# A four-layer recurrent and attention kernel: one setup block, the skip term on VectorE, and log decays spread by GpSimd

## The chip, the cores and the metric

The kernel runs on all 8 NeuronCores of one Trainium2 chip. Each core works on one batch element (of eight), with its own copy of the weights, and no core talks to another. The metric is the device time of the slowest core in microseconds, the median over several executions. A core has five engines with instruction queues of their own that meet only at semaphores: TensorE (matrix products), VectorE, ScalarE, GpSimd, and SyncE (SP), which here only issues DMAs.

## The reference

Four layers follow one another on a 128-wide residual stream. Layer 0 is a state space recurrence with feedback, and a mixture of 8 experts whose result gates it. At each time step:

```python
xBC = silu(xBC_t + y_prev @ W_rxbc.T)          # the output of the step before feeds back
dtr = silu(dt_t + y_prev @ W_rdt.T)
dt = softplus(dtr + dt_bias); dA = exp(dt * A)  # 4 heads of 64 channels
state = state * dA + dt * x_h * B               # 64 x 128 per head
y = (state * C).sum(-1) + D_param * x_h         # D_param * x_h is the skip term
g = y * silu(z_t)
yn = g * rsqrt(mean(g * g) + EPS) * norm_w
```

Layer 1 is an attention and a coupling net of three cycles, layer 2 an attention with 16 experts, layer 3 an attention with a gated relative position bias and a feed-forward net. The feed-forward matrices of layer 3 are butterfly products: the up and the down matrix (512 wide) are each put through 9 stages, each of which mixes pairs of rows at distance 1, 2, 4, ... 256 with coefficients of their own. Seven of these distances stay within a block of 128 rows, two go across blocks.

## The kernel before, in words

A core has 512 tokens, kept as 128 features by 512 tokens (`P` = 128, `TOK` = 512), in 4 chunks of 128. The recurrence is solved by sweeps: a sweep computes all 512 steps in chunked form from the feedback of the sweep before. There are 2 sweeps in bfloat16 and 5 in float32 in one block (`recurrence`), with the units of the expert mixture set into TensorE's order at fixed places and in fixed numbers (`FILL`: head, cross, own, tail, after). More sweeps run only if a flag says that the last one still moved; with this data they don't.

The program is a row of blocks (`stage`). Within a block each engine runs its list in the order written; between blocks all engines meet. The recurrence is preceded by three such blocks:

- `first_norm` loads x0, `centre`, `ident` and seven tensors for the butterfly, and normalizes x0.
- `prepare_stage` makes the feed-forward matrices of layer 3. For each of 7 inner stages, two sides (up, down) and 4 blocks, ScalarE scales a permutation matrix (`mats`, L1873), TensorE multiplies it with the block (L1857), and VectorE adds the block's own part from PSUM (L1900): 56 of each. The stages across blocks run on VectorE alone (L1882, L1885), first for the down side, last for the up side, whose result TensorE transposes (L1860) and VectorE copies (L1909). The bias rows of layer 3 are two matmuls at its start (L1848), copied out (L1894) and stored to DRAM. SP issues the loads of mixer and experts here.
- `mixer_setup` projects x (L241, L249), copies the projections on ScalarE (L273, L274), runs the causal convolution in 12 taps on VectorE (L334), picks the expert of each token (L305 to L323), scales weights, builds `d_diag`, a diagonal matrix of the skip coefficients (L297), and makes the hidden inputs of four experts (L344).

In a sweep, TensorE makes exp(cumulative log decays) for the inter-chunk part with one matmul for each head (L579: a 64-column weight, the head's log decay broadcast, against the triangular `upto`), then the products of the own chunk (L595) on top of the skip term (L589, `d_diag` times x, two matmuls of 64 columns for a pair of heads), and the part from the states (L604). VectorE scales the latter (L855), adds both (L859) and gates (L861). ScalarE squares (L729), TensorE sums squares (L611), ScalarE makes the reciprocal root (L732, L734), VectorE applies it and feeds back (L866 to L872). GpSimd makes `lda_upto`, 4 products of 128 by 512 (L650), and in sweep 0 multiplies the expert inputs (L632). ScalarE's order has its table loads in it.

Layer 1 begins with small matmuls, while VectorE has three small scalings (L1147 to L1149) and GpSimd clears the stacks of the later attentions with 8 memsets (L1285); TensorE's twist is L1014.

## Time and profile before

| what | value |
|---|---|
| median of 3 runs | 517.05 us (516.81 to 521.53) |
| the profiled execution | 517.59 us |
| span of its slowest core (of 8: 511.2 to 515.8) | 515.8 us |
| TensorE busy, share of the span | 431.9 us, 84% |
| VectorE | 332.5 us, 64% |
| ScalarE | 297.5 us, 58% |
| GpSimd | 171.8 us, 33% |
| first norm and butterfly | 0 to 38.5 us |
| mixer setup | 38.5 to 59.8 us |
| sweeps and mixture | 59.8 to 278.5 us |
| layer 1 | 281.7 to 325 us |
| layers 2 and 3 | 325 us to the end |

The profile is of one execution, and of its slowest core. Times count from the first instruction of that core. In the rows below, PE is TensorE's matmuls, PEld its weight loads, DVE VectorE, ACT ScalarE, POOL GpSimd, and L579 is line 579 of the kernel. A float32 matmul shows as two records. A matmul's end is modelled and overlaps the next one, so the start of the next says how long it really held the engine. The clock is that granted to TensorE, 1.00 for full speed. The number in square brackets is the idle time of the engine ahead of the instruction, with what ended it.

### The profile page before, as it was taken

Reading aid. Unit: us, or ns where it says so; the run is one execution under the profiler, and the core shown is the slowest. Engines: PE = TensorE matmul, PEld = TensorE weight load, DVE = VectorE, ACT = ScalarE, POOL = GpSimd, SP = SyncE. Lnnn points to the kernel's source line nnn. Section 1 sums busy time; section 2 is a strip of 40 time slices with the busy share of each in tenths; the row PEclk is TensorE's granted clock in tenths of the full one; section 3 lists DMA queues with packets and bytes.
Section 4 is the critical chain, followed back from the end, with each engine's and each line's share of the span. In section 5 each row is a group of like instructions: output and inputs, shape, how many; then the busy total and the mean of one; then the engine's idle time right before and its main releaser. Section 6 shows DMA issues by size and latency. Waiting matters only on the chain. (4 is left out here: it accounts for less than half of the span.)

```text
span 515.8 us, 8530 instructions; the slowest of 8 cores (511.2 to 515.8 us)
## 1 busy us (share of the span) xinstructions
PE 431.9 (84%) x2866; PEld 250.6 (49%) x2866; DVE 332.5 (64%) x899; ACT 297.5 (58%) x689; POOL 171.8 (33%) x178
## 2 busy tenths in 40 slices
PE   4949187699998999999992777899999868799993
PEld 1844133334645555464641445444666343577772
DVE  1986586564737576684854155457888144899983
ACT  4925772625427161533525255648999255899992
POOL 0002193302004050330503900161750013799950
PEclk9986677889999999999997798699999988999997
DMA  5860404910000000000000774066200003600000
GB/s 131 205 224 0 166 1 124 268 35 0 2 1 1 1 0 1 0 2 0 1 1 6 194 233 143 24 159 147 69 18 1 1 15 93 139 2 3 1 4 20
DMA packets 14883, 31.41 MB, mean 61 GB/s; under 512 B 4740, under 2 KB 9172, under 8 KB 14036
## 3 DMA queue, kind: packets, MB, share of 16 engines
q1 hardware_dynamic: 14836, 30.81, 21.9%
q8 instruction: 26, 0.43, 0.4%
q14 instruction: 21, 0.17, 0.1%
HBM read 28.84 MB, written 1.97 MB: 60 GB/s over the span
## 5 line engine op out<-in xcount | busy, mean ns | idle before, releaser
L1431 ACT ACTIVATE l_sc<-l_sc,l_nmax 128x512 f32<-128x512 f32 (+3 forms) x128 | 81.1, 637 | 6.5 <-DVE l_nmax L1496 6.2
L1496 DVE CUSTOM_DVE_ANT_0 l_sc<-bank,l_gb 128x512 f32<-128x512 f32 (+3 forms) x128 | 71.5, 582 | 7.8 <-PE bank L1373 7.0
L1380 PE MATMUL bank<-ident,l_sc 128*128 128x128 f32 x416 | 69.3, 280 | 5.4 <-ACT l_sc L1431 4.2
L1464 POOL TENSOR_TENSOR l_gb<-l_position_bias,l_gate 128x512 f32<-128x512 f32 x56 | 58.0, 1062 | 8.5 <-DVE l_nmax L1496 8.5
L1380 PEld LDWEIGHTS bank<-ident,l_sc 128*128 128x128 f32 x416 | 47.7, 140 | 26.8 <-ACT l_sc L1431 23.4
L650 POOL TENSOR_TENSOR l_lda_upto<-l_upto,l_lda 128x512 f32<-128x512 f32 x20 | 20.2, 1039 | 117.2 <-DVE l_lda L795 117.2
L1373 PE MATMUL bank<-k_stack,q_stack 96*128 96x512 bf16 (+3 forms) x128 | 42.6, 343 | 1.0 <-DMA k_stack<-l_parts_dram_k 1.0
L1360 DVE COPY l_PT<-bank 128x512 f32<-128x512 f32 (+3 forms) x64 | 37.4, 585 | 3.4 <-PE bank L1380 3.0
L476 PE MATMUL bank<-l_xe,l_position_bias 128*128 128x512 f32 x64 | 34.5, 674 | 0.3 <-POOL l_xe L632 0.3
L729 ACT ACTIVATE l_t<-l_g 128x512 f32<-128x512 f32 (+1 forms) x14 | 8.8, 629 | 44.0 <-DVE l_g L861 44.0
L1358 ACT ACTIVATE l_PT<-bank 128x512 f32<-128x512 f32 (+3 forms) x64 | 32.1, 502 | 0.0
L1390 PE MATMUL bank<-l_PT,l_vm 128*32 128x128 f32 x832 | 29.3, 276 | 1.8 <-DVE l_PT L1360 1.8
L484 PE MATMUL bank<-l_position_bias 128*128 128x512 f32 x64 | 29.7, 599 | 0.0
L1274 POOL MEMSET l_vm<- 128x2048 f32 x2 | 3.6, 1810 | 70.2 <-POOLq L43 70.2
L1431 ACT ACTIVATION_READ_ACCUMULATOR l_sc<-l_sc,l_nmax 128x1 f32 x128 | 24.9, 194 | 0.0
L510 PE MATMUL bank<-l_Yb,l_w_r 128*128 128x512 bf16 x104 | 24.4, 379 | 0.0
L1390 PEld LDWEIGHTS bank<-l_PT,l_vm 128*32 128x32 f32 x832 | 20.8, 109 | 7.1 <-ACT l_PT L1358 4.2
L538 PE MATMUL bank<-l_lda_upto,l_after 128*128 128x512 f32 x40 | 20.3, 627 | 2.3 <-POOL l_lda_upto L650 2.0
L839 DVE TENSOR_TENSOR l_GM<-l_decay,l_Gm 128x512 f32<-128x512 f32 (+1 forms) x28 | 22.2, 793 | 0.0
L1453 POOL TENSOR_TENSOR l_gb<-w_rel,w_slope 128x512 f32<-128x512 f32 x16 | 16.2, 1040 | 14.8 <-DVE l_nmax L1496 14.8
L476 PEld LDWEIGHTS bank<-l_xe,l_position_bias 128*128 128x128 f32 x64 | 12.9, 212 | 14.9 <-issue 13.3
L868 DVE TENSOR_TENSOR l_g<-l_g,l_rs 128x512 f32<-128x512 f32 x10 | 6.9, 687 | 20.3 <-ACT l_rs L734 20.3
(394 smaller groups left out, 920.0 us busy)
## 6 DMA issues: line engine op xcount, KB each, us to landing
l_position_bias<-l_bias_rows_dram SPq DMA_DIRECT2D x16, 448.0 KB, 5.6
l_position_bias<-in_w SPq DMA_DIRECT2D x2, 2048.0 KB
l_xe<-moe_pick SPq DMA_DIRECT2D x1, 2048.0 KB, 8.9
l_position_bias<-moe_coef SPq DMA_DIRECT2D x1, 2048.0 KB, 11.0
l_share<-l_share_dram SPq DMA_DIRECT2D x4, 512.0 KB, 6.0
q_stack<-l_parts_dram_q SPq DMA_DIRECT2D x2, 864.0 KB
k_stack<-l_parts_dram_k SPq DMA_DIRECT2D x6, 288.0 KB
l_parts_dram_q<-l_parts SPq DMA_DIRECT2D x6, 128.0 KB, 1.7
```

The source lines that it names most:

```text
L476: pe.matmul(bank[:, :], w["w1"][:, e, f * P:(f + 1) * P], w["xe"][:, e, :], start=(e == 0), stop=False)
L484: last = pe.matmul(ps[UP_BANKS[e % 2]][:, :], w["w2"][:, e, f, :], w["h"][:, f, :], start=(f == 0), stop=(f == FT - 1))
L510: last = pe.matmul(ps[n][:, :], w_r[:, part, h, p * P:(p + 1) * P], Yb[:, h, 0:TOK], start=(h == 0 and part == 0), stop=(h == 1 and part = ...
L839: dve.tensor_tensor(GM[:, c, :, :], decay[:, c, :, :], Gm[:, c, :][:, None, :].to_broadcast([P, NHM, P]), ALU.mult).then_inc(s["GM_done"], 1)
L1358: engine.activation(dst, src, ACT.Copy).then_inc(s["act_copied"], 1)
L1360: engine.tensor_copy(dst, src).then_inc(s[copier(n) + "_copied"], 1)
L1373: pe.matmul(ps[SCORE_BANKS[n % NBUF]][:, 0:k], stacks[0][:, g, c, i * P:(i + 1) * P], stacks[1][:, g, c, 0:k], start=True, stop=True).then ...
L1380: last = pe.transpose(ps[TURN_BANKS[n % NTURN]][:, j * P:(j + 1) * P], sc[:, n % RING_TILES, j * P:(j + 1) * P], mem["ident"][:, :])
L1390: last = pe.matmul(ps[OUT_BANK][cols, i * P:(i + 1) * P], vm[:, g, j, cols], PT[:, m % 2, c, j, :], start=False, stop=(g == GROUPS - 1 and ...
L1431: act.activation(sc[:, n % RING_TILES, 0:k], sc[:, n % RING_TILES, 0:k], ACT.Exp, scale=-1.0, bias=nmax[:, n:n + 1], accum_out=rsum[:, i, ...
L1464: pool.tensor_tensor(t["gb"][:, n % n_gate, :], bias(h, i), gate[:, i, h:h + 1].to_broadcast([P, NT]), ALU.mult).then_inc(s["pool_gated"], 1)
L1496: dve.tensor_tensor_reduce(sc[:, n % RING_TILES, 0:k], mem["ps"][SCORE_BANKS[n % NBUF]][:, 0:k], b, 1.0, 3e38, ALU.add, ALU.min, nmax[:, n ...
```

## The change

- **One setup block.** `first_norm`, `prepare_stage` and `mixer_setup` become one `setup_stage`, in which each engine's list interleaves norm, butterfly and mixer setup. The butterfly's groups of 4 blocks (14 groups, up and down by turns) use 3 banks in turn in place of 8. ScalarE makes the up side's matrices, GpSimd the down side's. Loads are reordered, and each part waits for its own loads. The bias row matmuls and the store of the bias rows go to the end of the block. Hidden inputs of experts 0 to 3 go from VectorE to ScalarE.
- **The up side's two stages across** move to the start of layer 1, with its transposes, the copy of `w_up` and `hbias`. Until then the up side lies in the space of `l2_wd`, layer 2's down projection weights, whose load is therefore issued in layer 1, after the bias loads, and waited for in layer 2.
- **The skip term.** `d_diag` and its matmuls go; VectorE computes x times `d_skip` plus the state part, in one instruction for each half, ahead of the sum.
- **Log decays.** GpSimd copies the 12 log decays of chunks 1 to 3 to 64 columns each (`lda_rep`); a matmul then has a weight of 128 columns for two heads, 6 for 12.
- **More sweeps**: the loop of 3 and its second check are gone; one loop remains for data that has not settled.

```diff
 def recurrence, TensorE
                 need(pe, "dtx_done", k, CK)
+                need(pe, "rep_done", k, 1)
                 for j in range(2):
                     for c in range(1, CK):
-                        for i in range(2):
-                            head = c * NHM + 2 * j + i
-                            last = pe.matmul(ps[2 + j][HF * i:HF * (i + 1), chunk(c)], lda[:, head:head + 1].to_broadcast([P, HF]), m["upto"][:, :], ...)
+                        heads = slice((c - 1) * NHM + 2 * j, (c - 1) * NHM + 2 * j + 2)
+                        last = pe.matmul(ps[2 + j][:, chunk(c)], m["lda_rep"][:, heads, :].rearrange("p h f -> p (h f)"), m["upto"][:, :], ...)
...
                 def own_chunks(j):
                     need(pe, "decay_done", k, 3 + j)
-                    for h in (2 * j, 2 * j + 1):
-                        half = slice(HF * (h % 2), HF * (h % 2 + 1))
-                        pe.matmul(ps[j][half, :], m["d_diag"][:, j, half], av[:, X_T[j], :], start=True, stop=False, skip_group_check=True)
 GpSimd, after lda_upto
+                pool.tensor_copy(m["lda_rep"][:, :, :], m["lda"][:, NHM:][:, :, None].to_broadcast([P, HN - NHM, HF])).then_inc(s["rep_done"], 1)
 VectorE, after t_mul
+                for j in range(2):
+                    need(dve, "t_mul", k, j + 1)
+                    dve.scalar_tensor_tensor(g[:, j, :], av[:, X_T[j], :], m["d_skip"][:, j:j + 1], E[:, j, :], ALU.mult, ALU.add).then_inc(s["skip_done"], 1)
                 for j in range(2):
                     need(dve, "intra_mm", k, j + 1)
-                    dve.tensor_tensor(g[:, j, :], E[:, j, :], ps[j][:, :], ALU.add).then_inc(s["t_add"], 1)
+                    need(dve, "skip_done", k, j + 1)
+                    dve.tensor_tensor(g[:, j, :], g[:, j, :], ps[j][:, :], ALU.add).then_inc(s["t_add"], 1)
```

The new block, by engine, cut to its order (mix, move and make_mats take a group g of 4 blocks: even up, odd down; `need` stands for a wait):

```diff
+ SP:     x0, centre, coef, down, swap, up, first loads of the mixture, w_in, conv_w, conv_b, ident,
+         vec, w_r, w_rdt, w_out, w_dt, dt_bias, A_log, upto, after, rel_embed, onehot, expert weights;
+         need pick_done: store pick, wait, spread it to xe; need ct_done: store coef;
+         need row_done 2: store the bias rows, wait until they are stored
+ GpSimd: memsets; make_mats 1, 3; w_rdt in parts; make_mats 5; starting weights; make_mats 7, 9, 11, 13; memset E
+ TensorE: norm; mix 0; mean of x; expert affinities; mix 1; project 0, 1; mix 2; mean of squares; need oh: transpose picks;
+         project 2; mix 3; project 3; mix 4; project 4; mix 5; project 5; need coef_done: transpose coefficients;
+         mix 6; dt projections; mix 7 to 13; need z_done 1: the two bias row matmuls
+ ScalarE: norm; make_mats 0, 2; square; exp; projected 0, 1; make_mats 4; Ln, Exp; pick; projected 2, 3; make_mats 6;
+         exp of A_log; need ct_mm: coefficients; make_mats 8; w_r in bfloat16; make_mats 10; hidden inputs 0 to 3;
+         make_mats 12; table load; the two gates (z_done); the two copies of bias rows (row_done); table load
+ VectorE: across down (16 instructions); norm; move 0; x minus mean; routing (9 instructions); move 1; taps 0 of pair 0, 1;
+         move 2; taps 1, 2; xh; move 3; d_skip, scaling of w_r and w_out; taps 0 of pair 2, 3; move 4; taps 1, 2;
+         move 5; a_neg; move 6; dt_raw; move 7 to 13
+ mix: pe.wait_ge(s["moved"], n - len(BUTTERFLY_BANKS) + 1) ahead of block n from the fourth on
```

```diff
 layer 1, VectorE, after the three small scalings
+            across(dve, s, "across", 0, up_coef, 0, 1, f["up_inner"], t["up_tmp"], P + 1)
+            dve.wait_ge(s["across"], FT3)
+            across(dve, s, "across", 1, up_coef, 1, 2, t["up_tmp"], f["up_inner"], P + 1)
+            dve.wait_ge(s["across"], 2 * FT3)
+            dve.tensor_tensor(f["hbias"][:, :], f["up_inner"][:, :, P], W["l3_ubias"][:, :], ALU.add).then_inc(s["up_read"], 1)
             dve.tensor_scalar(qT[:, :], ps[q_bank][:, :], -P ** -0.5, None, ALU.mult)
+            dve.wait_ge(s["up_turned"], 1)
+            dve.tensor_copy(f["w_up"][:, :], ps[v_bank][:, :]).then_inc(s["up_done"], 1)
 layer 1, TensorE, between layer(0, 1) and twisted(0)
+            pe.wait_ge(s["across"], 2 * FT3)
+            for b in range(FT3):
+                last = pe.transpose(ps[v_bank][:, b * P:(b + 1) * P], f["up_inner"][:, b, 0:P], mem["ident"][:, :])
...
+            pe.wait_ge(s["up_done"], 1)          # ahead of the v matmuls
 layer 1, SP, after the bias loads
+            sp.wait_ge(s["up_done"], 1)
+            sp.wait_ge(s["up_read"], 1)
+            lent_load(sp)
```

`across` is one stage across blocks: four `tensor_scalar` of 128 by 128 or 129 (own part), then four `scalar_tensor_tensor` (the far block's part added).

## Rows read from the trace of the kernel before

**Rows 1.** Busy time of each engine in three stretches; instructions in brackets, TensorE clock, DMA.

```profile
0.00:38.50 38.50, 24.44 (x128) 19.17 (x128) 25.79 (x94) 21.33 (x63) 1.05 (x8) 0.95 0.72 187
38.50:59.80 21.30, 14.28 (x40) 7.63 (x40) 15.21 (x35) 12.85 (x21) 3.34 (x17) 0.66 0.15 49
119.00:278.50 159.50, 149.35 (x819) 81.48 (x817) 101.28 (x225) 68.89 (x126) 37.85 (x36) 0.99 0.00 1
```

**Rows 2.** Costliest groups of the page and of 0 to 59.8 us: busy, mean ns, idle.

```profile
L650 POOL TENSOR_TENSOR l_lda_upto<-l_upto,l_lda 128x512 f32<-128x512 f32 x20 | 20.2, 1039 | 117.2 <-DVE l_lda L795 117.2
...
L1873 ACT ACTIVATE l_GM<-l_act,l_coef 128x128 f32<-128x128 f32 x56 | 17.6, 389 | 2.4 <-DMA l_E<-in_bucket_onehot 2.2
```

**Rows 3.** Timeline of the setup: start us, us, engine, line, operation, count, idle before.

```profile
29.07 1.11 DVE L1900 SCALAR_TENSOR_TENSOR l_rs<-l_rs,l_coef,bank 128x128 f32<-128x128 f32 x4
...
32.18 0.86 DVE L1882 TENSOR_SCALAR l_S<-l_g,l_coef 128x129 f32<-128x129 f32 x4
32.96 1.13 DVE L1885 SCALAR_TENSOR_TENSOR l_S<-l_g,l_coef,l_S 128x129 f32<-128x129 f32 x4
...
44.11 0.60 ACT L273 ACTIVATE l_decay<-bank 128x512 f32<-128x512 f32 x1 [0.41 <-PE bank L241]
44.60 0.77 ACT L274 ACTIVATE l_pin<-bank,l_conv_b,l_conv_w 128x512 f32<-128x512 f32 x1
...
47.22 3.40 DVE L334 SCALAR_TENSOR_TENSOR l_pin<-l_decay,l_conv_w,l_pin 128x512 f32<-128x512 f32 x5 [0.95 <-ACT l_pin L274]
...
59.84 0.22 ACT L689 ACTIVATE l_dt_abs<-l_dt_raw 128x16 f32<-128x16 f32 x1 [2.04 <-PEq L43]
```

**Rows 4.** First ten microseconds by halves, and stores of 128 KB with us to landing.

```profile
0.00:5.00 5.00, 0.70 (x2) 0.63 (x3) 0.00 (x0) 1.28 (x1) 1.05 (x8) 1.00 0.60 98
5.00:10.00 5.00, 3.11 (x8) 1.61 (x6) 0.85 (x2) 2.48 (x6) 0.00 (x0) 1.00 0.79 217
...
l_parts_dram_q<-l_parts SPq DMA_DIRECT2D x6, 128.0 KB, 1.7
```

**Rows 5.** Timeline of GpSimd and of VectorE at the start of the mixer setup.

```profile
38.73 0.31 POOL L220 MEMSET l_E<- 128x256 f32 x1
...
38.62 0.51 DVE L297 TENSOR_SCALAR l_d_diag<-ident,l_vec 128x128 f32<-128x128 f32 x1 [0.66 <-PEq L43]
38.82 0.57 DVE L298 TENSOR_SCALAR l_position_bias<-l_position_bias,l_vec 128x512 f32<-128x512 f32 x1
```

**Rows 6.** Timeline of the fourth sweep of float32, TensorE and then ScalarE and TensorE.

```profile
223.43 1.53 PE L579 MATMUL bank<-l_upto,l_lda 128*64 128x128 f32 x24 [0.62 <-DVE l_dtx L822]
...
225.52 1.08 PE L589 MATMUL bank<-l_act,l_d_diag 128*64 128x512 f32 x4
...
227.54 1.60 PE L604 MATMUL bank<-l_act,l_S 128*128 128x128 f32 x12
...
232.96 0.63 ACT L729 ACTIVATE l_t<-l_g 128x512 f32<-128x512 f32 x1 [0.69 <-DVE l_g L861]
...
233.63 1.88 PE L611 MATMUL bank<-l_t,ones 128*128 128x512 f32 x4
```

**Rows 7.** Timeline of TensorE at the end of sweep 1.

```profile
115.57 0.39 PE L611 MATMUL bank<-l_t,l_start_ones 128*128 128x512 bf16 x1 [0.87 <-ACT l_t L729]
```

**Rows 8.** Timeline of GpSimd and of VectorE in sweep 0.

```profile
76.82 1.71 POOL L632 TENSOR_TENSOR l_xe<-l_xe,ln_sq 128x512 f32<-128x512 f32 x1
...
77.33 1.48 DVE L834 TENSOR_TENSOR l_S<-l_S,l_small 128x256 bf16<-128x256 bf16 x1
```

**Rows 9.** Timeline of the start of layer 1: GpSimd, VectorE, TensorE.

```profile
281.74 1.80 POOL L1285 MEMSET q_stack<- 32x2048 bf16 x1 [1.68 <-POOLq L43]
...
282.83 0.73 DVE L1147 TENSOR_SCALAR l_half<-w_cvec 128x2 f32<-128x2 f32 x1
...
286.54 2.07 PE L1008 MATMUL bank<-xa,w_cn_w 128*128 128x256 f32 x4 [9.97 <-issue]
...
291.39 1.13 PE L1014 MATMUL bank<-xa,w_twist 128*128 128x512 f32 x2
```

495 lines of the change are left out of this document (264 added, 231 removed).

## The prediction

> **What bounds the kernel now.** I read the busy times by stretch first [rows 1]. There the reader is to see the first norm and the butterfly, together 38.5 us, and the mixer setup, 21.3 us. VectorE is busy for 25.8 of the one and 15.2 of the other, and no engine fills either: they wait for each other by turns, and in the second at a granted clock of 0.66. In the five full sweeps (119 to 278.5 us) TensorE is busy for 149 of 159.5 us, and there a queue of fixed order holds both the sweep's matmuls and the mixture's. Then the costliest groups of the page [rows 2] and the timeline of the setup [rows 3] for prices, one full sweep [rows 6], and the start of layer 1 [rows 9], where the diff puts work that stood in the setup. The recurrence begins when ScalarE's first small activation runs, at 59.84 us [rows 3].
>
> **Part 1, one setup block.** The loads are issued in the order x0, centre, coef, down, swap, up. The queue moved 217 GB/s in the second five microseconds and 0.49 MB (98 GB/s) in the first [rows 4]; centre, x0, coef and down are 0.70 MB, so the down side can start at 6.0 us, swap (0.46 MB) is in at 8.1 and up at 9.3. I lay the instructions in program order on each engine with the durations of [rows 2, 3].
> - VectorE: across the down side, 16 instructions, 4.0 us (four TENSOR_SCALARs take 0.86, four multiply-adds 1.13, twice each), plus about 1.0 us behind GpSimd's first eight matrices: 6.0 to 11.1. Norm output to 11.9 (9.5 before). Up blocks, 1.08 for four (1.11 in the row, and the next four overlap its end): to 13.0. Mean subtracted and routing chain, 3.0 us as before: to 16.0. Second butterfly group to 17.1.
> - TensorE has queued that second group ahead of the first two projections, and its fourth block needs a bank that VectorE frees only after the routing chain. So the projections run from 16.6 to 18.3, and ScalarE's copies of them (0.60 and 0.77 us, overlapped 1.26) end at 18.8 and 20.1. VectorE waits 1.7 us for the first; the third group ends at 21.9, four taps (0.67 us each: five took 3.40) at 24.6, xh at 25.3, fourth group at 26.4, weights scaled at 28.0.
> - Again a group stands ahead of project(3): copied out at 28.1. Taps and groups 4 to 5 follow to 34.3. TensorE has project(5), the coefficient transposes and group 6 in its way: VectorE waits 1.0 us, group 6 ends at 36.5, the dt projections cost 0.8, and groups 7 to 13 (7 x 1.08 = 7.6 us) end at 44.9.
> - ScalarE makes 28 matrices in place of 56 (17.6 us for 56 [rows 2], 0.32 each), GpSimd the other 28 at about 0.3 (a quarter of the 1.04 us of a 512-wide product, and a little [rows 2]). ScalarE also gets hidden inputs 0 to 3 (0.7 us each, as its copy with scale and bias of that width, 0.77 less the overlap), a table load (1.28 us) and the gates after its last matrices: the first gate is done at 45.4.
> - What was hidden now ends the block: the two bias row matmuls (512 columns, 0.86 us each as the two of the mean square, 1.88 for both [rows 6]) wait for that gate, then 0.6 us of copy, the store (issue 0.4 us, and 1.7 as the stores of the parts [rows 4]) and the wait of SP for it, 49.9. Barrier 0.7: the recurrence starts at 50.6 in place of 59.84, **9.2 us less**. Bounds: of VectorE's 41.0 us to 59.8 [rows 1] 8.9 leave the block (the up side across and its copy 4.9, hidden inputs 1.9, row copies 1.3, diagonals 0.8); 6.0 + 32.1 + a tail of 5.7 make 43.8 us with no waits (16.0 less); with 4 us more, if TensorE runs the projections and small matmuls at half clock as it did from 38.5 on (granted clock 0.66 [rows 1]), 54.6 (5.2 less).
> The removed third block and the inner loop of 3 sweeps are not run in this data's path; I give them nothing, since the branch around them is taken in either kernel.
>
> **Part 2, the sweeps.** One full sweep [rows 6]: the 24 records of the log-decay matmuls take 1.53 us (1.46 until the next begins), 12 matmuls of 64 columns in the time of six: the two halves already ran side by side. Six full-width ones cost the same, less at most 0.1 us, and GpSimd's copy of 768 columns (at most 1.5 us, by the 1.04 us of a 512-wide product [rows 2], and taken as 1.0 since it reads one operand) ends over 1 us ahead of its use. The skip matmuls cost TensorE 0.91 us twice (1.08 less the overlap with the next). The first pair stands ahead of the own-chunk products, which end when VectorE's last decay product is there: gone, the inter matmuls start at 227.4, not 227.54. The second pair only lets the mixture fill start 0.91 us earlier. VectorE gets two multiply-adds, 1.35 us (0.67 each as the taps [rows 3]), exactly between inter_mm and the sum. Its last g is done at 232.93, just ahead of the square; now 232.93 + 1.35 - 0.15 = 234.13. ScalarE's square ends 0.66 us later, 234.8, and the second mean-square matmul, which began at 234.49 (0.86 after the first), must wait for it: **+0.35 us** a sweep, 1.7 us in five. TensorE's saved 1.8 us turns into idle time, since its fills are fixed in number.
> Sweep 1 is already bound by VectorE there (0.87 us of wait for ScalarE's square [rows 7]): 1.35 less 0.7 us of bf16 matmuls ahead of it, +0.7. Sweep 0: GpSimd multiplies expert inputs right after the log decays, and VectorE's products of two SBUF tiles each wait for one of GpSimd's (a 128x256 one took 1.48 us, ending 0.28 after the product that it waited for [rows 8]). The copy of 1.0 us is ahead of all of them: +1.0, and +0.5 by the skip. **Together +3.9 us.** Low end: +0.5, if the skip hides under a late matmul; high end +6, if every sweep pays like sweep 1 (1.0).
>
> **Part 3, layer 1.** 16 instructions across, hbias and the copy of w_up come onto VectorE, four transposes onto TensorE ahead of the twist, which waits for all 16. VectorE's three small scalings are done at 283.6 us, while TensorE's first matmul starts at 286.54 and the twist at 291.39 [rows 9]. Cover is thus 7.8 us for 4.1. But GpSimd clears the stacks there, 8 memsets of 1.77 us to 295.8, and a TENSOR_SCALAR of 128x2 took 0.73 us, to 283.56, where the first memset, 1.80 us from 281.74, had ended at 283.54. The same shows in the old setup: a 128x128 one took 0.51 us beside a memset, ending 0.09 us after it, against 0.86 for four elsewhere; its successor began 0.2 us behind it, while it was held [rows 5]. Eight of the sixteen are of that kind. If two pass between two memsets, the sixteen end at 293.5; TensorE is late by 2.1, with 0.5 us of transposes: **+2.7 us**. Low end 0.6 (none wait, the transposes remain), high end +7.8 (one passes between two memsets, across ends at 298.6). I take the middle because of that successor.
> The Trainium skill, page "SBUF — State Buffer", section "Who interferes with whom", says that a VectorE instruction in a mode that uses both ports and a GpSimd instruction exclude each other for a whole instruction, and that one with two SBUF inputs minds only a GpSimd instruction that reads. By the first half the eight are held and by the second the multiply-adds are not, which is the count used above; without that rule the term would be its low end.
> The down projection weights of layer 2 (576 KB) are loaded after layer 1's bias loads, done near 312 us; they have until the last matmuls of layer 2, so nothing.
>
> **Sum.** -9.2 + 3.9 + 2.7 = -2.6 us. The profiled execution took 517.59 us (span 515.8 and 1.8 around it), so 515.0; the median of the runs shown is 0.5 us under it: **514.4 us**. About 1%, 5.2 us, is what a measurement of this kernel can tell from no change; this is within it (511.9 to 522.2).
>
> **Rivals.**
> - *The setup packs tighter and layer 1 hides the rest.* For: TensorE's clock was 0.95 over the first 38.5 us [rows 1], and the loads keep ahead. Against: the in-order stalls above. -12 + 3.5 + 0.6 = -8: 509. Chance 0.30.
> - *TensorE is the bound of the sweeps.* For: 149 of 159.5 us busy. Then 1.8 us a full sweep come off: -9.2 - 9 + 2.7 = -15.5: 501.5. Against: [rows 6], where the square would come too late. Chance 0.07. [...]
> - *Slower, by one lock.* Each stack memset lets one VectorE instruction through, so layer 1's TensorE stands at the transposes from 291.9 to 298.6 us with scores, gates and the first coupling behind it: +7.8; with sweeps at +5 and setup only 6 less, +6.8: 523.9. It decides once across ends after 297 us. Chance 0.13.
> - *The log-decay matmuls really halve* (0.7 us a sweep): VectorE's decay products still end later, so not a microsecond changes; it has no chance of its own.
>
> **Numbers.** Forecast 0.50, with its own range 511 to 518.5. With the rivals at 0.30, 0.07 and 0.13: faster by over 1% 0.38 (the first two, and the forecast's lowest edge), within 0.50, slower 0.12. Range 504 to 522: it leaves out most of the second rival and of the slower one.
>
> **What would show it.** First small activation of the recurrence near 50.6 us, with SP's wait for the bias store as the block's last event; VectorE waits ahead of the first tap; TensorE idle ahead of the second mean-square matmul in each full sweep, which gets 0.35 us longer; the log-decay matmuls still 1.3 to 1.5 us; across in layer 1 stretched to about 10 us with instructions that end with a memset, and TensorE idle ahead of the transposes. I am wrong if the setup ends under 47 or over 54 us, if a full sweep gets shorter, or if the TENSOR_SCALARs in layer 1 run at 0.22 us.

## The result, and the profile after

The changed kernel takes 530.5 us (median of 10 runs, 528.3 to 535.2), the kernel before 517.3 beside it: ratio 1.024, 95% interval 1.020 to 1.028. It is slower by 13 us; I had forecast 514.4 with 0.12 on slower. The profiled execution took 530.96 us. In some executions of every kernel here, the one before included, the cores of one die or of both show a lower granted clock and take some 8 us longer; a time below that comes mostly from such executions is marked (low clock), and there I read the marks and the spans of the other cores.

The page of the changed kernel, its first lines and two groups of its fifth part (the form of [rows 2]):

```profile
span 528.9 us, 8294 instructions; the slowest of 8 cores (523.1 to 528.9 us)
...
L803 POOL TENSOR_TENSOR l_lda_upto<-l_upto,l_lda 128x512 f32<-128x512 f32 x20 | 20.2, 1040 | 118.2 <-DVE l_lda L949 118.2
...
L236 POOL TENSOR_TENSOR l_GM<-l_act,l_coef 128x128 f32<-128x128 f32 x28 | 12.0, 452 | 31.5 <-PE bank L247 23.1
```

No single group of the page grew by 13 us, so the time has to be looked for by stages. Three marks stand in every kernel: the first small activation of the recurrence, ScalarE's gate at its end (the tanh of the mixture's output), and the tanh of the coupling gate in layer 1. Each number is the median over the eight cores of one profiled execution, in us:

| kernel | first mark | from there to the gate | gate to coupling gate |
|---|---|---|---|
| before | 59.2 | 211.3 | 23.4 |
| changed | 59.6 | 218.4 | 25.8 |
| forecast of the change | -9.2 | +3.9 | +2.7 |
| measured | +0.4 | +7.1 | +2.4, and +2.1 behind it |

Behind the coupling gate the changed kernel needs 222.6 us to its end and the kernel before 220.5. These are medians over the cores and add up to 12.0; between the slowest core of either kernel the same four stretches grew by 0.9, 7.1, 3.1 and 2.0, and that is the 13.1 us. The first two terms were too good, the first by far the most. The third nearly fits up to the coupling gate, but only as the sum of two misses, as the experiments show.

**The setup.** The timeline of VectorE in the changed kernel, slowest core, in the form of [rows 3]:

```profile
8.83 0.88 DVE L197 TENSOR_SCALAR l_S<-l_rs,l_coef 128x128 f32<-128x128 f32 x4 [8.83 <-DMA l_rs<-in_l_down]
...
13.73 0.74 DVE L78 TENSOR_TENSOR xa<-bank,ln_rs 128x256 f32<-128x256 f32 x2
...
17.39 0.69 DVE L456 TENSOR_TENSOR ln_xc<-xa,bank 128x512 f32<-128x512 f32 x1 [1.36 <-PE bank L335]
...
25.49 0.75 DVE L442 SCALAR_TENSOR_TENSOR l_pin<-l_decay,l_conv_w,l_pin 128x512 f32<-128x512 f32 x1 [2.81 <-ACT l_pin L383]
...
43.91 1.64 DVE L255 SCALAR_TENSOR_TENSOR l_g<-l_g,l_coef,bank 128x129 f32<-128x129 f32 x4 [1.96 <-PE bank L247]
...
47.66 1.29 DVE L255 SCALAR_TENSOR_TENSOR l_g<-l_g,l_coef,bank 128x129 f32<-128x129 f32 x4
48.87 1.28 DVE L255 SCALAR_TENSOR_TENSOR l_rs<-l_rs,l_coef,bank 128x128 f32<-128x128 f32 x4
...
54.02 1.29 DVE L255 SCALAR_TENSOR_TENSOR l_w_down<-l_rs,l_coef,bank 128x128 f32<-128x128 f32 x4
```

The reader is to see three things. The down side is there at 8.83 us, not at 6.0 (7.0 to 8.8 on the eight cores). Each idle time in brackets is small, but they add up: 9.3 us between 8.8 and 55.3, where I had laid in 2.7. And a group of four moves comes every 1.21 us where nothing is between (47.66 to 48.87), not every 1.08: 1.8 us over fourteen groups. 2.8 + 6.6 + 1.8 makes 11.2; the last move ended 10.4 us later than forecast (55.3 against 44.9). The tail behind it, 5.5 us to the recurrence, was forecast at 5.7. GpSimd's 28 matrices cost 0.43 us each (12.0 us in the page's line), where I had taken 0.3.

**Layer 1.** VectorE and TensorE of the changed kernel, and its stretches of 290 to 310 us (the columns are those of [rows 1]):

```profile
291.12 0.73 DVE L1312 TENSOR_SCALAR l_half<-w_cvec 128x2 f32<-128x2 f32 x1
...
291.31 2.56 DVE L197 TENSOR_SCALAR l_up_tmp<-w_l_wd,w_up_across 128x129 f32<-128x129 f32 x4
293.79 1.12 DVE L200 SCALAR_TENSOR_TENSOR l_up_tmp<-w_l_wd,w_up_across,l_up_tmp 128x129 f32<-128x129 f32 x4
294.95 2.70 DVE L197 TENSOR_SCALAR w_l_wd<-l_up_tmp,w_up_across 128x129 f32<-128x129 f32 x4
...
290.38 2.07 PE L1168 MATMUL bank<-xa,w_cn_w 128*128 128x256 f32 x4 [5.74 <-issue]
...
298.76 1.11 PE L1206 MATMUL bank<-ident,w_l_wd 128*128 128x128 f32 x4 [3.31 <-DVE w_l_wd L200]
299.67 1.91 PE L1174 MATMUL bank<-xa,w_twist 128*128 128x512 f32 x2
...
290.00:300.00 10.00, 6.31 (x17) 3.84 (x18) 9.01 (x23) 3.39 (x6) 9.98 (x6) 0.67 0.71 187
300.00:310.00 10.00, 10.00 (x24) 4.58 (x23) 2.51 (x5) 1.92 (x5) 4.64 (x3) 0.50 0.81 183
```

Four TENSOR_SCALARs take 2.56 and 2.70 us, four multiply-adds of the same width 1.12. Between them the memsets of GpSimd end at 291.82, 293.72, 295.61 and 297.51 us, and the last TENSOR_SCALARs end in pairs just behind: at 291.91 and 291.98, 293.81 and 293.87, 295.70 and 295.76, 297.59 and 297.66, two for each memset. TensorE stands for 3.31 us ahead of the transposes (2.96 to 3.39 on the eight cores), and then works at the lower clock: granted 0.50, that is 1.2 GHz, the twist at 1.91 us on every core where the kernel before had 1.13 [rows 9]. How long it stays there differs: to 313 us and beyond on cores 0, 5 and 7 and to 304.7 on core 2, while on the other four it is back at 1.00 by 298.6 to 300.8 us. And it begins layer 1 after 5.74 us of idle time, not 9.97 [rows 9].

### The profile page after: what moved, and what is told of

Read it like the earlier page. It is cut to its first block and busy times, and to the rows that moved or that the text cites. A ratio compares the mean times of both kernels' runs of the same rounds, so it can differ in the third digit from the quotient of the medians.

```text
span 528.9 us, 8294 instructions; the slowest of 8 cores (523.1 to 528.9 us)
## 1 busy us (share of the span) xinstructions
PE 434.5 (82%) x2746; PEld 251.7 (48%) x2746; DVE 345.2 (65%) x906; ACT 292.8 (55%) x667; POOL 189.0 (36%) x212
## 5 line engine op out<-in xcount | busy, mean ns | idle before, releaser
L803 POOL TENSOR_TENSOR l_lda_upto<-l_upto,l_lda 128x512 f32<-128x512 f32 x20 | 20.2, 1040 | 118.2 <-DVE l_lda L949 118.2
L1556 PEld LDWEIGHTS bank<-ident,l_sc 128*128 128x128 f32 x416 | 47.7, 140 | 26.8 <-ACT l_sc L1607 23.5
L993 DVE TENSOR_TENSOR l_GM<-l_decay,l_Gm 128x512 f32<-128x512 f32 (+1 forms) x28 | 25.0, 892 | 0.0
L748 PE MATMUL bank<-l_GM,l_dtx 128*64 128x128 f32 (+1 forms) x192 | 16.7, 290 | 8.8 <-DVE l_GM L993 8.8
L236 POOL TENSOR_TENSOR l_GM<-l_act,l_coef 128x128 f32<-128x128 f32 x28 | 12.0, 452 | 31.5 <-PE bank L247 23.1
```

Source lines behind the costliest of these rows:

```text
L993: dve.tensor_tensor(GM[:, c, :, :], decay[:, c, :, :], Gm[:, c, :][:, None, :].to_broadcast([P, NHM, P]), ALU.mult).then_inc(s["GM_done"], 1)
L1556: last = pe.transpose(ps[TURN_BANKS[n % NTURN]][:, j * P:(j + 1) * P], sc[:, n % RING_TILES, j * P:(j + 1) * P], mem["ident"][:, :])
```

## Experiments on the sweeps

My theory after the result: the two edits cost 7 us by themselves, most of the surplus over my 3.9 from GpSimd. Rival: the skip term, by the idle times and the clock of TensorE. The first kernel is the kernel before with both edits, the second with the skip term alone:

```
+ dve.scalar_tensor_tensor(g[:, j, :], av[:, X_T[j], :], m["d_skip"][:, j:j + 1], E[:, j, :], ALU.mult, ALU.add)
- pe.matmul(ps[j][half, :], m["d_diag"][:, j, half], av[:, X_T[j], :], start=True, stop=False, ...)
  (only in the first:)
+ pool.tensor_copy(m["lda_rep"][:, :, :], m["lda"][:, NHM:][:, :, None].to_broadcast([P, HN - NHM, HF]))
```

> The kernel before, with the two edits of the sweeps and nothing else of the change: the skip term on VectorE, the log decays spread by GpSimd. The sweeps of the changed kernel, from the first one's start to the gate of layer 1, are 7.1 us longer than before's in the profiles (279.24 - 60.78 against 271.24 - 59.84). Theory A, that all of this is the work of the two edits: the gate comes 6 to 8 us later than before's, and the time is 5 to 8 us above the kernel before (ratio 1.010 to 1.016), with the second product of an expert's sum and VectorE's first product of the sweep beside each other at 1.4 us in place of 0.7 in sweeps 4 to 6. Theory B, my forecast's size of +3.9: ratio 1.006 to 1.009. Theory C, that the sweeps were longer because of what the new setup block left behind (other start of the clock, loads still in flight): ratio 1.000 to 1.004.

> The kernel before with the skip term added on VectorE and the matmuls of the diagonal taken out, the log decays as before. If the gate's delay in the sweeps comes mostly from GpSimd being 0.82 us later with the experts' sums in sweeps 4 to 6 (theory A of the run before), this kernel is only 2 to 3.5 us slower than the kernel before (ratio 1.004 to 1.007): VectorE gets two instructions of 0.70 us each sweep, of which some 0.35 lie on the path. If the missing matmuls of the diagonal cost as much (TensorE now waits for each of VectorE's products, and the clock falls), it is 4 to 7 us slower (1.008 to 1.014), and the run with both edits is hardly slower than this one.

Measured: 523.0 us with both edits (ratio 1.012, 1.008 to 1.016), 520.7 with the skip term alone (1.007, 1.004 to 1.009). The sweeps take 217.1 us (216.6 to 219.0) and 214.8 us (214.7 to 215.1) where the kernel before takes 211.3. So the skip term is 3.5 us, and the spread 2.3 us more. In the first, theory A held; in the second, 3.7 us in time and 3.5 in the sweeps are at the upper edge of its 2 to 3.5.

The skip term costs the same in every full sweep: 0.50 to 0.52 us, with 1.0 us in the first two sweeps together (medians over the cores). TensorE's timeline shows where, in the last sweep of the changed kernel (slowest core):

```profile
270.12 1.13 PE L764 MATMUL bank<-l_t,ones 128*128 128x512 f32 x2 [0.62 <-ACT l_t L883]
271.44 1.12 PE L764 MATMUL bank<-l_t,ones 128*128 128x512 f32 x2 [0.20 <-ACT l_t L883]
```

Both mean-square matmuls wait for ScalarE's square now; in the kernel before, all four records ran without a wait [rows 6]. With the skip term alone the two waits are the same, 0.62 and 0.20 us.

What the spread does stands in the last sweep. GpSimd's and VectorE's timeline, first with the skip term alone, then with both edits (core 0 of each):

```profile
252.20 1.26 POOL L642 TENSOR_TENSOR l_gff<-l_gff,ln_rs 128x512 f32<-128x512 f32 x1
...
253.63 0.68 DVE L837 TENSOR_TENSOR l_GM<-l_decay,l_Gm 128x512 f32<-128x512 f32 x1
254.56 0.69 DVE L837 TENSOR_TENSOR l_GM<-l_decay,l_Gm 128x512 f32<-128x512 f32 x1
```

```profile
250.90 0.82 POOL L649 COPY l_lda_rep<-l_lda 128x768 f32<-128x768 f32 x1
...
255.19 1.27 POOL L641 TENSOR_TENSOR l_gff<-l_gff,ln_rs 128x512 f32<-128x512 f32 x1
...
255.57 1.44 DVE L837 TENSOR_TENSOR l_GM<-l_decay,l_Gm 128x512 f32<-128x512 f32 x1
257.26 0.68 DVE L837 TENSOR_TENSOR l_GM<-l_decay,l_Gm 128x512 f32<-128x512 f32 x1
```

In the first the second expert's sum ends at 253.46, 0.17 us ahead of VectorE's first decay product. GpSimd's copy of 0.82 us takes that margin away: the sum ends at 256.46, in the product, which takes 1.44 us, and TensorE's own-chunk products wait for it. By sweeps, both edits against the skip term alone (medians over the cores): +0.7 us in the first two together, nothing in sweep 2, -0.3 in sweep 3, and +0.5 in each of sweeps 4 to 6, where the sums of the experts run. That makes 1.9 us. The rest is TensorE's clock: on four of the eight cores one or two of the late sweeps take 1.0 to 1.2 us longer, and these have a granted clock of 0.94 or 0.95, all others from sweep 2 on 1.00. In the changed kernel every core has one such sweep; in the kernel before and with the skip term alone no core has one.

If the copy's place on GpSimd is the cause, the copy is free on an engine where nothing of VectorE's waits behind it, which the third kernel tries:

```
- pool.tensor_copy(m["lda_rep"][...], m["lda"][...])          (behind lda_upto)
+ act.activation(m["lda_rep"][...], m["lda"][...], ACT.Copy)   (behind the last decay)
```

> The kernel before with both edits of the sweeps, but the log decays are spread by ScalarE behind its last decay (it waits 1.7 us there), so that GpSimd does in the sweeps what it did before the change. The skip term alone took the sweeps from 211.3 to 214.8 us, both edits to 216.7 to 219. Theory A, the second edit costs 2 to 4 us only since GpSimd's products and the experts' sums come 0.8 us later and beside VectorE's products: the sweeps take 214.5 to 215.2 us, as with the skip term alone. Theory B, it is the matmuls and TensorE's wait for the spread: 216.5 us or more; a copy of 768 columns on ScalarE is some 0.8 to 0.9 us and could itself hold up the log-decay matmuls by 0.3 us a sweep, which would be 2 us.

Measured: the copy takes 0.83 us on ScalarE, and on six cores the sweeps take 214.7 to 214.8 us, those of the skip term alone; on two they take 216.3 and 216.4, the difference lying in the first two sweeps, and from sweep 2 on all eight cores match the skip term alone within 0.03 us a sweep. No late sweep is at a lower clock. The 24 decay products of sweeps 1 to 6 are back from 778 to 680 ns. (Time 530.0 us, low clock; the kernel before took 524.6 beside it, low clock too.) The matmuls and their wait are not the cost.

## Experiments on layer 1

One edit in the changed kernel:

```
  def _(pool):
+     pool.wait_ge(s["across"], 2 * FT3)
      clear_stacks(pool, stacks, range(0, 8))
```

> The changed kernel, but GpSimd clears the stacks of layer 1 only after VectorE has brought the up weights across. Theory A: the 128x129 TENSOR_SCALARs of that work are held up by the memsets (eight of them in 5.3 us where each costs about 0.3 us alone), so they come down to about 0.3 us each, the work takes some 3.5 us in place of 7.4, TensorE does its transposes 3.5 to 4 us earlier, and the time falls by 3 to 6 us against the changed kernel (ratio to the kernel before 1.012 to 1.018 in place of 1.024), more than the 3.9 if the clock does not fall behind the wait. Theory B: the instructions are slow for another reason (their own form, the table loads, the loads of the bias): they keep their length and the time stays within 1 us of the changed kernel. Theory C: the late memsets get in the way of what comes after (the coupling's products on VectorE, the stacks' loads), and what was won is lost again: within 1 us though the eight are short.

Measured: 521.1 us, ratio 1.009 (1.006 to 1.012), 9.4 us less than the changed kernel. VectorE's and TensorE's timeline of this kernel (slowest core):

```profile
289.10 0.86 DVE L197 TENSOR_SCALAR l_up_tmp<-w_l_wd,w_up_across 128x129 f32<-128x129 f32 x4
289.88 1.13 DVE L200 SCALAR_TENSOR_TENSOR l_up_tmp<-w_l_wd,w_up_across,l_up_tmp 128x129 f32<-128x129 f32 x4
291.05 0.87 DVE L197 TENSOR_SCALAR w_l_wd<-l_up_tmp,w_up_across 128x129 f32<-128x129 f32 x4
...
294.00 0.66 PE L1207 MATMUL bank<-ident,w_l_wd 128*128 128x128 f32 x4
294.49 1.02 PE L1175 MATMUL bank<-xa,w_twist 128*128 128x512 f32 x2
```

The eight instructions are down from 5.3 to 1.7 us with the work unchanged, and the multiply-adds, which were never held, stay at 1.13. There is no idle time ahead of the transposes, and the twist takes 1.02 us. From gate to coupling gate it is now 20.2 us in place of 25.8. The twist is at 1.02 us on all eight cores here, and was at 1.91 or 1.92 on all eight of the changed kernel. So the lock cost 3.5 us of VectorE and 3.0 to 3.4 of TensorE, and with the lower clock behind that gap 5.6 us up to the coupling gate and 2.0 behind it (220.6 us, from 222.6). The clock's part differs from core to core: in the changed kernel gate to coupling gate is 26.8 us on the four cores where the clock stays low longest, 24.7 on two and 23.9 and 23.8 on the last two, so 3.6 to 6.6 us more than the 20.2 here. The 9.4 us are more than the 3 to 6 that theory A had; some 1.5 of them lie ahead of the gate, where nothing was changed, and are the spread between executions.

The second thing in layer 1 was the idle time of TensorE ahead of its first matmul. I had given nothing to the branch behind the recurrence. One edit in the kernel before:

```
- with nc.Fori(0, MORE_SWEEPS): recurrence(nc, mem, [m], out)
- settled = nc.values_load(...); with nc.If(settled < 1): ... with nc.Fori(0, TOK - SWEEPS - MORE_SWEEPS): recurrence(...)
+ with nc.Fori(0, TOK - SWEEPS): recurrence(nc, mem, [m], out)
```

> The kernel before with one edit: behind the recurrence, where it branches over a loop of 3 sweeps, a second test and a loop of the rest, there is now one loop of all of them under one test, as in the changed kernel. None of it is run with this data, and I gave it nothing in the forecast. Theory A, the code that is jumped over costs time: from TensorE's last work before the branch to its first matmul in layer 1 it is idle for 9.0 to 10.0 us in the kernel before and 5.5 to 6.0 in the changed one, so this kernel's idle time falls to about 5.8 us and its time by 3.5 to 4 us (ratio 0.992 to 0.994). Theory B, the idle time came down by something else in the changed kernel (loads, the store's place, what VectorE does): it stays at 9 to 10 us and the ratio at 1.000.

Measured: 522.3 us beside 525.8 (both low clock; ratio 0.995, 0.990 to 1.000), and from gate to coupling gate 19.8 us on each of the eight cores, where the kernel before has 23.2 to 23.7. First matmul and first reduction of layer 1, kernel before with one test:

```profile
281.01 2.08 PE L1002 MATMUL bank<-xa,w_cn_w 128*128 128x256 f32 x4 [5.52 <-issue]
...
281.14 0.69 DVE L1139 TENSOR_REDUCE l_gm<-xa 128x1 f32<-128x512 f32 x1 [3.92 <-issue]
```

Both engines start together; in the kernel before the same reduction of VectorE starts at 282.23, and TensorE's matmul 4.3 us behind it [rows 9]. TensorE's idle time is 5.5 to 5.7 us on the eight cores, 9.0 to 10.0 in the kernel before. So the change had a gain of 3.6 us that I had not seen. It also took away a cover: TensorE now needs the transposed weights that much earlier. What ends this idle time is looked at below, with the last three kernels.

## Experiments on the setup

Three kernels, each the changed one with other orders. The first one writes the norm's output on VectorE ahead of the down side:

```
+ norm_on_vector(dve, s, mem, xn, NORM_BANKS)
  dve.wait_ge(s["down_loaded"], 32)
  across(dve, ...)
  across(dve, ...)
- norm_on_vector(dve, s, mem, xn, NORM_BANKS)
```

> The changed kernel, but VectorE writes the first norm's output ahead of bringing the down weights across (it was made to wait for these loads and their eight and eight instructions, till 13.7 us, though the statistics were there by about 10). Theory A, a late start of one in-order chain moves all that is behind it: the routing, the projections and the first tap start some 3 to 4 us earlier, and the recurrence's first instruction, at 60.8 in the changed kernel, comes at 57 to 58; the time falls by 2.5 to 4 us. Theory B, the 14 groups of moves on VectorE and their three banks are the bound and only swap places with the routing: the recurrence starts within 1 us of 60.8.

Measured: 531.1 us, first mark 59.7: theory A fell. The norm's output was there at 9.58 in place of 14.47, and the mean was subtracted at 17.55 in place of 17.39. TensorE's timeline of this kernel shows why:

```profile
10.11 0.94 PE L247 MATMUL bank<-l_g,l_GM 128*128 128x129 f32 x6 [1.94 <-DMA l_g<-in_l_up]
15.04 0.77 PE L247 MATMUL bank<-l_g,l_GM 128*128 128x129 f32 x2 [4.00 <-DVE l_g L255]
15.61 1.91 PE L335 MATMUL bank<-xa,ones_mean 128*128 128x512 f32 x2
```

The mean's matmul stands in TensorE's queue behind the first butterfly group, whose fourth block waits for a bank that VectorE frees after both steps across. Moving one engine's instruction was no use while the other's queue kept the old order. So the next kernel changes both queues, and the loads (ScalarE and GpSimd also make the matrices of groups 4 and 5 later):

```
  VectorE: norm; across step 1; mean, routing; across step 2; move 0; tap 0; move 1; taps 1, 2; move 2; xh; move 3; ...
  TensorE: norm; mean; affinities; project 0, 1; mix 0; mean square; pick; mix 1; project 2, 3; mix 2; coefficients; mix 3, 4; ...
  SyncE:   up side behind w_in instead of ahead of it
```

The third kernel keeps the order of the changed one and takes the bias rows out of the block's end:

```
  TensorE: bias row 0 ahead of mix 7, bias row 1 behind mix 10, instead of both behind mix 13
  SyncE:   no wait for the store of the rows; ScalarE waits for it in sweep 2
```

> The changed kernel with another order of the setup block and no instruction more or less: on VectorE norm output, the first step across of the down side, mean and routing, the second step across, then groups and taps in turn; on TensorE mean, affinities and the first two projections ahead of the first butterfly group; the first projections' weights loaded ahead of the up side. Writing the norm's output first alone moved nothing, since TensorE had the first group's fourth block, which waits for VectorE, ahead of the mean. Theory A, the block is late by stalls of queues in fixed order (VectorE stood 9.7 us of the 47 from 8.4 to 55.3 and TensorE waited seven times for a block's matrix or bank): the recurrence starts at 54 to 57 in place of 60.8, the time falls by 4 to 7 us. Theory B, the 14 groups in turn between three banks bound it (1.21 to 1.29 us a group, eight of them back to back at the end): the stalls move elsewhere, the recurrence starts within 1.5 us of 60.8.

> The changed kernel, but the two bias rows are worked out in the middle of the setup block (bank of the mean, behind the transposes of the coefficients), copied into memory that is free until sweep 2, and the block's end no longer waits for their store (the wait moves to ScalarE ahead of its first use of that memory, sweep 2). In the changed kernel the last move ends at 55.3 us and the recurrence starts at 60.8: row matmuls to 56.8, copies to 57.4, store and its wait to 59.2 or so, barrier. Theory A, this tail is a chain of its own: the recurrence starts at 57 to 58 and the time falls by 3 to 4 us. Theory B, the table loads on ScalarE (1.28 us, twice) and the end of the block are the tail whatever the rows do: the recurrence starts at 59 to 60 and the time falls by 1 to 2 us. Theory C, the rows cost in the middle what they cost at the end: no change.

Measured: with the other order the first mark is at 52.4 (50.6 to 55.0), 7.2 us earlier, and with the rows early and no wait at the end at 57.0 (55.9 to 58.5), 2.6 us earlier. The times are 530.0 and 535.3 us (low clock, as the 525.8 of the kernel before beside them). The other cores of the first are at 516.2 to 520.6, in the changed kernel at 523.1 to 528.9, and its one execution that is not low clock took 522.2 us. Theory A held for the order. For the tail the 2.6 us lie between A (3 to 4) and B (1 to 2), but they are the difference of two things. From the end of the last move to the first mark it is 1.5 us on each of the eight cores, where the changed kernel has 5.5: the rows, their copies and their store were 4.0 us of the tail, and the table loads, which are still there, were not (B fell). The last move, though, ends 1.4 us later (55.5 against 54.1, medians): the rows cost something in the middle too, as theory C had it. On the core that starts last, VectorE waits 1.03 us for the group that stands behind the second row's matmul.

## All together

The other order, the early rows, late clearing, one test, and the two edits of the sweeps undone; then one step on, with ScalarE making the diagonals and scaled weights where it waits, and TensorE's small matmuls in its bank waits:

```
- dve.tensor_scalar(w_raw[:, h, :], w_raw[:, h, :], vec[:, 2 + h:3 + h], None, ALU.mult)      (and w_out, d_diag)
+ act.activation(w_raw[:, h, :], w_raw[:, h, :], ACT.Copy, scale=vec[:, 2 + h:3 + h])
  TensorE: ... mix 3; project 4; dt; bias row 0; mix 4; project 5; bias row 1; mix 5 to 13
```

> Everything that the runs so far speak for, together: the changed kernel's setup block in the order of the run with another order, its bias rows early and no wait at its end, the matrices of the skip term and the log-decay matmuls as in the kernel before, the stacks cleared behind the work of VectorE in layer 1, one test behind the recurrence. By the changed kernel's 530.5 less 9.4 (stacks), less 6.0 (sweeps), less 3 to 4 (rows) and less 4 to 7 (order): 504 to 508, ratio 0.975 to 0.983. If order and rows are worth nothing (theory B of both): 515, ratio 0.996.

> The kernel with everything that the runs speak for, one step on: in its setup block VectorE stood still for only 4.9 us between 7.6 and 47.5 us, and 2.3 of them were the two bias row matmuls ahead of a group on TensorE. Here TensorE does the last two projections, the dt matmuls and both bias rows where it waits for banks anyway (it was idle for 4.1 us around the third to fifth group), and the diagonals and the scaled weights (2.1 us of VectorE) are made by ScalarE, which waits there for the statistics. Theory A, VectorE's own work is now the length of the block: the recurrence starts 3 to 4.5 us earlier, at a median of 45.5 to 47 over the cores in place of 49.8, and the kernel is 3 to 4 us faster than the one before it. Theory B, the eight last groups back to back wait for GpSimd's and ScalarE's matrices, whatever is ahead of them: 1 us or less.

Measured: first marks 49.8 and 45.8 (45.2 to 46.3), sweeps 211.1 and 210.9. The first took 520.8 us (low clock), and in its profiled execution, 515.5 us, its cores are at 502.7 to 506.6 and one at 513.5; the second took 507.8 us (median of 4), with cores at 497.8 to 502.7. In the two executions of the second that are not low clock it took 504.8 and 504.9 us, where the kernel before took 516.5 and 517.7 in two such beside it: 12 us, 2.4% faster than before (two executions of either, so no interval), 25 us faster than the change. VectorE's timeline of the second kernel:

```profile
12.48 0.67 DVE L465 TENSOR_TENSOR ln_xc<-xa,bank 128x512 f32<-128x512 f32 x1
...
18.24 1.41 DVE L454 SCALAR_TENSOR_TENSOR l_pin<-l_decay,l_conv_w,l_pin 128x512 f32<-128x512 f32 x2
...
29.33 1.30 DVE L255 SCALAR_TENSOR_TENSOR l_g<-l_g,l_coef,bank 128x129 f32<-128x129 f32 x4 [1.34 <-PE bank L247]
...
43.40 1.29 DVE L255 SCALAR_TENSOR_TENSOR l_w_down<-l_rs,l_coef,bank 128x128 f32<-128x128 f32 x4
```

The first tap is at 18.2 us, not 25.5, and only one idle time of over half a microsecond is left from 9 to 44.7 us. The last move ends at 44.7 us: my 44.9, in an order of the queues that the change did not have.

TensorE was late into layer 1 here again, though there is one test. Three more kernels, on the second one: the code of the kernel before behind the recurrence; the bias loads later; padding in the code that is jumped over.

```
  (1) two tests and two loops, as in the kernel before
  (2) + sp.wait_ge(s["q_mm"], 1)     ahead of bias_loads(sp)
  (3) + 48 or 96 pe.matmul(mem["ps"][0][0:1, 0:1], worst, worst) inside the branch that is not taken
```

> The same kernel, but the code behind the recurrence is as in the kernel before: a loop of 3 sweeps, a second test, a loop of the rest, none of which runs. With one test TensorE's first matmul of layer 1 came 5.6 to 6.0 us after its last work in the changed kernel and in the kernel before with one test, but 8.8 to 10.2 us after it in the kernel that puts all together, which has one test too. Theory A, the second test and its loop cost 3.6 us by themselves: this kernel starts layer 1 on TensorE at least as late as the one with one test beside it. Theory B, what decides is where the code behind the jump happens to lie for an engine's instruction load, not its length: idle time of 5.6 to 6.0 or of 8.8 to 10.2 us, and it may well be the short one here and the long one beside it, or one engine other than TensorE that starts late.

> The kernel with the scaled weights on ScalarE, but SyncE issues layer 1's bias loads (16 of 448 KB, which layer 3 needs) only after TensorE's product with wq, not at the layer's start. In that kernel VectorE and ScalarE start layer 1 at 265.9 and TensorE's first matmul comes at 269 to 272, 9.0 to 9.6 us after its last; in the changed kernel and in the kernel before with one test it came with the others, after 5.6 to 6.0. Theory A, TensorE waits for its own instructions, and their load stands behind the bias loads in the DMA queues: with the loads later it starts with the others, idle time 5.6 to 6.0 us, and layer 1 gets 3 to 3.6 us shorter (gate to coupling gate 19 to 20.5 us in place of 22 to 24), the time falls by 3 us to about 502. Theory B, the instructions' load is late or long whatever else is loaded: idle time as it was, time within 1 us.

> The kernel with the scaled weights on ScalarE, and 48 tiny matmuls of TensorE in the code that is jumped over behind the recurrence (never run). Theory B of the run before and of the one with two tests, where the code behind the jump lies decides: TensorE's idle time ahead of layer 1 changes to 5.6 to 6.0 us here or in the run with 96. Theory C, neither place nor length of TensorE's code matters: 9.0 to 9.6 us in both.

> As the run before with 96 tiny matmuls in place of 48: another place for the code behind the jump, the same two theories and numbers.

TensorE's first matmul of layer 1, with one test (slowest core), and, in the kernel with 96 matmuls of padding, that and the twist (core 4):

```profile
272.08 2.08 PE L1177 MATMUL bank<-xa,w_cn_w 128*128 128x256 f32 x4 [9.69 <-issue]
```

```profile
270.46 2.07 PE L1182 MATMUL bank<-xa,w_cn_w 128*128 128x256 f32 x4 [8.80 <-issue]
...
278.73 2.07 PE L1188 MATMUL bank<-xa,w_twist 128*128 128x512 f32 x2 [2.49 <-issue]
```

Measured, over the eight cores: idle times of 8.9 to 9.7 us with one test, 8.6 to 10.7 with two, 8.4 to 9.4 with late bias loads, 8.9 to 11.2 with 48, 8.8 to 11.2 with 96. None gives the 5.5 back. (The medians of their times are 511.5, 511.8, 511.5 and 523.1 us, low clock.) Later bias loads only take the spread out of the stretch to the coupling gate (22.1, 21.9 to 22.3, in place of 23.1, 22.1 to 23.8), and its other cores are at 498.5 to 502.5, much as without. So it is neither the second test as such nor the bias loads. The padding shows that code which is never run can move an idle time: with 96 the twist begins on six of the eight cores after 0.8 to 2.5 us of waiting for no other engine, in a place where no other kernel has any, and coupling gates come up to 5 us later.

What TensorE waits for stands in the DMA record, which lists transfers of instructions by themselves (kind `instruction`, queues q8 and q14; those of q8 are of 16 KB each). In the ten kernels with the long idle time, on all 80 cores, one or two transfers of q8 start between TensorE's last work and its first matmul of layer 1, and the last of them lands 1.3 to 2.2 us ahead of that matmul, on 76 cores 1.3 to 1.6. In the six with the short one, on all 48 cores, none starts before the matmul; the next one starts 0.6 to 2.2 us behind it. Ahead of the late twist it is the same: a transfer of q8 has landed 1.3 to 1.5 us before it on the six cores that wait. So in the one case TensorE starts with what is at hand, and in the other it starts when a load of instructions is in. That q8 is TensorE's own is read from this coincidence alone, and what decides in which kernel the load is needed first stays open.

## Why the forecast was wrong, by its steps

- **Part 1, -9.2, measured +0.4: the step that failed is the walk down the queues, "down side can start at 6.0 us" and the idle times behind it.** From a queue's rate I made an arrival for each load in order; but down, swap and up were there at 8.8, 10.0 and 10.7, close together, with the loads behind them in flight too: 2.8 us (1.0 to 2.8 over the cores). Then 6.6 us more of idle time than the two waits that I had named, and 1.8 in the price of the moves (1.21 us a group, not 1.08). That the idle time is the order and not the work is shown: the same instructions in another order are 7.2 us earlier. The tail was forecast right, in size (5.7 against 5.5) and in cause: without the rows and their store 1.5 us of it are left. The clock, which I had in the bounds, is not the cause: core 4 had a granted 1.00 from 10 to 30 us and started at 60.5, core 2 had 0.56 and 0.76 and started first, at 57.5.
- **Part 2, +3.9, measured +7.1: the mechanism of the skip term was right and its size a little low, the one of the spread was missed.** The wait is for the square, as forecast, but at both mean-square matmuls, 0.62 and 0.20 us, where I had only the second late; the log-decay matmuls are at 1.60 us and no faster. Skip: 2.95 forecast (five times 0.35, 0.7, 0.5), 3.5 measured (five times 0.5, and 1.0 in the first two). Spread: 1.0 forecast, for sweep 0 alone, 2.3 measured. I had asked whether GpSimd's copy is ready in time, not what is queued behind it: in the late sweeps the experts' sums, whose cover was 0.17 us; and I had no term for a sweep at a lower clock. That term is also most of the 1.3 us between both edits alone (217.1) and the changed kernel (218.4): there sweep 5 takes 30.0 us on core 4, at a granted 1.00, and 30.9 to 31.2 on the other seven, at 0.94 or 0.95, and core 4 has its slow sweep next. Why the clock falls in one kernel on four cores and in the other on all is not shown.
- **Part 3, +2.7, measured +2.4 to the coupling gate and +2.1 behind it: the lock works as forecast, two TENSOR_SCALARs for each memset, but its price was mis-sized, and a gain beside it was missed.** The near fit is luck: the lock costs 7.6 us, not 2.1 (5.6 and 2.0), and "I give them nothing" for the removed loop was wrong by -3.6 us; with 0.4 us for the work itself (20.2 us with late clearing against 19.8 without the work; my low end was 0.6) that makes 5.6 + 0.4 - 3.6 = 2.4. Counted from the gate, across ended after 19.5 us, earlier than the 22.3 of my forecast, but TensorE stood at the transposes 3.9 us earlier than I had it, and I had put no price on a TensorE that stands 3 us and then runs at half clock.
- **The slower rival** named the lock, and its numbers look right: across ending at 298.6 us (measured 298.7) and a price of 7.8. Both are luck. It had one instruction for each memset, where two pass, and 298.6 was meant for a layer 1 that begins when the kernel before's does; this one begins 8.0 us later, so that from the gate it is 19.5 us measured against 27.4. I held it for unlikely because I let only one of its three parts decide; that the in-order setup would give nothing had no rival of its own, and there most of the miss lies.
- **What held: who is held up by whom.** Four multiply-adds of 1.12 us beside memsets and four TENSOR_SCALARs of 2.56: by the Trainium skill, "SBUF — State Buffer", section "Who interferes with whom", the one form shares nothing with a GpSimd instruction that only writes and the other excludes it, and the run with late clearing agrees (1.13 and 0.86 us). The decay product that takes 1.44 us beside a GpSimd sum and 0.68 behind it shows the third case: there the same section says that an instruction of VectorE with two inputs in SBUF contends with a GpSimd instruction that reads, and this trace agrees. And the rival in which TensorE bounds the sweeps fell: it was busy for 149 of 159.5 us [rows 1], work was taken from it, and each full sweep got 0.5 us longer.

## What to carry to other kernels

Where several engines with fixed queues hand small pieces to each other, a merged block is as long as its in-order stalls: walk the queues of all engines together, give every wait a number, and if an instruction is moved on one engine, look for what stands ahead of its consumer on the next. When something is added to GpSimd, look not at when its result is needed but at what it pushes into VectorE's way; a margin of 0.2 us is none. And look at a stall of TensorE twice: once for itself, once for the clock behind it, which here cost up to 3 us more on half of the cores. A number that fits may be the sum of two misses: check the terms, each from a mark of its own.

## What the runs showed of the hardware

- A gap of 3.0 to 3.4 us in TensorE's work in layer 1 left the granted clock at 0.50 on all eight cores, back at 1.00 some 3 us after the gap on four of them and 9 to 16 us after it on the other four, with a twist of 1.91 us in place of 1.02; without the gap 5.6 us were saved up to the coupling gate and 2.0 behind it, for a lock of 3.5.
- VectorE's TENSOR_SCALARs were held beside GpSimd memsets that followed one another: two got through for each memset of 1.8 to 1.95 us (0.65 us each in the mean, 0.22 without the memsets), while multiply-adds beside the same memsets stayed at 0.28 us each.
- Code behind a branch that is never run cost 3.6 us: TensorE stood for 5.5 to 6.0 us ahead of its first matmul in six kernels and for 8.4 to 11.2 us in ten. In the ten, on all 80 cores, a 16 KB transfer of instructions landed 1.3 to 2.2 us before that matmul; in the six, on all 48, none started before it. What decides it is open; the number of tests alone is not it.
- Loads issued one after another did not land at the pace of the bytes ahead of them: of three of 256 to 448 KB, which I had put at 6.0, 8.1 and 9.3 us, the first was there at 7.0 to 8.8 us on the eight cores, and on the slowest all three within 1.9 us.
